# A routed feed-forward stage on Trainium2: slot numbers laid over all rows by SBUF-to-SBUF transfers, not by spread matmuls

### What is the reference?

```python
def _L0_ffn_ref(x, gate_w, ln_w, ln_b, fc1s, b1s, fc2s, b2s):
    xf = x.reshape(-1, d)                       # 1024 tokens x 128
    scores = softmax(xf @ gate_w.T, axis=-1)    # 8 experts
    vals, idx = top_k(scores.T, 128)            # each expert keeps 128 tokens
    y = layernorm(xf[flat_idx]) * ln_w + ln_b
    h = gelu(einsum('knd,nfd->knf', y, fc1s) + b1s)
    out = (einsum('knf,ndf->knd', h, fc2s) + b2s) * kept_w[..., None]
    return xf.at[flat_idx].add(out)             # scatter-add
```

### What was edited?

The slot numbers of a token are first copied 16 times by ScalarE (`screp`), so that turning them gives 16 equal rows for each expert, 128 in all. For each expert one transfer on SyncE's queue then reads its 16 rows (1024 bf16 numbers each) from SBUF and writes them 8 times, to all 128 rows of one of four buffers `slotb`. VectorE compares 1024 columns at once from there. The spread matmuls, their selector `esel` and the clearing of `slotT` are gone. The second picks of VectorE move: the first two tiles ahead of the first compare, the others behind the low half.

```diff
@@ -62,6 +62,7 @@
 ROUND_OF = {blk: r for r, parts in enumerate(ROUNDS) for _, _, blk in parts}
 RING = 8
 
+LAID = 4
 RESIDUAL_ROUNDS = (5, 6)
 SECOND_PICKS = {0: (0, 2), 1: (2, 5), 2: (5, T)}
 VGROUPS = ((0, 4), (4, HBLK))
@@ -166,10 +167,11 @@
 
         arena_c = sb("arena_c", [P, 8192])
         vraw, vaug, pT = lay(arena_c, ([P, HBLK, D], [P, B, 2, 12, 32], [P, RING, S]))
-        ygT, hid, aff, left, wsel, wrow, slotT, sm = lay(arena_c, (
+        ygT, hid, aff, left, wsel, wrow, slotT, sm, slotb = lay(arena_c, (
             [P, E0 * P], [P, 2, FT, P], [P, T, E1], [P, T, E1], [P, T, E1],
-            [P, E0 * P // 2], [P, T * P // 2], [P, T, SK]))
+            [P, E0 * P // 2], [P, T * P // 2], [P, T, SK], [P, LAID * T * P // 2]))
         slotT = slotT.bitcast(BF16)
+        slotb = slotb.bitcast(BF16).rearrange("p (r c) -> p r c", r=LAID)
         wrow = wrow.bitcast(BF16)
         screp, = lay(arena_c, ([P, T, E0, P // E0],))
         arena_d = sb("arena_d", [P, E0 * F0])
@@ -242,7 +244,6 @@
         sc3 = sb("sc3", [P, T, 4 * E0], BF16)
         screst = sb("screst", [P, T, E0])
         wslot = sb("wslot", [P, E0])
-        esel = osb[:, :].bitcast(BF16)
 
         negmax = sb("negmax", [P, T])
         negb = sb("negb", [P, T])
@@ -265,7 +266,7 @@
         pad_zero ones_ready x1_ready x1T_psum x1T_ready logit_psum lgsub_ready lgexp_ready sc_ready screp_ready gatec_ready srep_psum srep_ready
         signs_ready count_ready ok_ready nok_psum delta_ready prefix_ready cand_ready thr_psum gteq_ready pre_psum above_ready slot_ready
         cleared gsum_psum gsum_ready pick_ready yh_ready ylo_ready res_ready gath_psum ygT_ready wrow_psum wrow_ready w_psum w_ready
-        esel_ready slotT_psum slotT_ready slotb_psum fc1_psum hid_ready schi_ready screst_ready sclo_ready
+        sreps_ready slotT_psum slotT_ready fc1_psum hid_ready schi_ready screst_ready sclo_ready
         fc2_psum ohi_ready olo_ready pickT_ready scat_psum scT_ready back_psum x2_ready
         shift_ready y3a_ready y3b_ready s1_psum maskneg_ready cmat_ready centred_psum centred_ready negmax_ready p1_ready srec_ready p1T_psum p1T_ready
         cw_psum cw_ready r1_psum r1_ready o1_psum x3_ready y3_ready y3T_psum y3T_ready y3hi_ready y3lo_ready
@@ -303,7 +304,9 @@
             return bank[:, (3, 4, 7, 7)[g], 0:B * SK]
 
 
-        SLOT_BANKS = (5, 1)
+        def spread_count(e):
+            return laid_count(QUADS - 1 - (e + 1) % 2) + 16 * (e // 2 + 1)
+
         ROW_BANKS = (4, 0)
 
         def second_bank(e):
@@ -352,6 +355,14 @@
             sp.dma_start(fc2[:, :, :, :], fc2_d).then_inc(L["fc2"], 16)
             for n in range(3):
                 sp.dma_start(rec[:, n, :], rec_d[n]).then_inc(Z["rec_ready%d" % n], 16)
+            sp.wait_ge(Z["slotT_ready"], 2)
+            for e in range(E0):
+                if e >= 2:
+                    sp.wait_ge(Z["laid%d" % (e % 2)], spread_count(e - 2))
+                if e >= LAID:
+                    sp.wait_ge(Z["pickT_ready"], e - LAID + 1)
+                own = slotT[e * P // E0:(e + 1) * P // E0, None, :]
+                sp.dma_start(slotb[:, e % LAID, :], own.broadcast_to([P // E0, E0, T * P])).then_inc(Z["laid%d" % (e % 2)], 16)
             for n in range(3, PAIRS):
                 sp.wait_ge(Z["split_ready"], n - 2)
                 sp.dma_start(rec[:, n % 3, :], rec_d[n]).then_inc(Z["rec_ready%d" % (n % 3)], 16)
@@ -461,8 +472,6 @@
             pool.tensor_copy(yhi[:, :, :], xn[:, :, :]).then_inc(Z["yh_ready"], 1)
             pool.wait_ge(Z["shift_ready"], 4)
             tokens(res, 1, rplus, shift, "res_ready")
-            pool.tensor_copy(esel[:, :].rearrange("p (e j) -> p e j", e=E0), ident[:, 0:E0, None].broadcast_to([P, E0, P]))\
-                .then_inc(Z["esel_ready"], 1)
             pool.wait_ge(Z["yh_ready"], T + 1)
             pool.tensor_tensor(ylo[:, :, :], xn[:, :, :], f32(yhi[:, :, :]), ALU.subtract).then_inc(Z["ylo_ready"], 1)
             pool.wait_ge(Z["schi_ready"], 1)
@@ -473,7 +482,6 @@
             pool.wait_ge(Z["sclo_ready"], 2)
             pool.tensor_tensor(sc3[:, :, 2 * E0:3 * E0], screst[:, :, :], sc3[:, :, E0:2 * E0], ALU.subtract)\
                 .then_inc(Z["sclo_ready"], 1)
-            pool.memset(slotT[:, :].bitcast(F32), 0.0).then_inc(Z["cleared"], 1)
 
             pool.wait_ge(Z["gath_psum"], 2)
             pool.wait_ge(Z["wrow_psum"], 2)
@@ -803,9 +811,9 @@
                                   slot[:, t, g * n:(g + 1) * n, None].broadcast_to([P, n, P]), ALU.is_equal)\
                     .then_inc(Z["pick_ready"], 1)
 
-            def pick_turned(e, b):
-                dve.wait_ge(Z["slotb_psum"], 2 * e + b + 1)
-                dve.tensor_scalar(pickT[:, e, b * S:(b + 1) * S], bank[:, SLOT_BANKS[b], :], const("row"), None, ALU.is_equal)\
+            def pick_turned(e):
+                dve.wait_ge(Z["laid%d" % (e % 2)], spread_count(e))
+                dve.tensor_scalar(pickT[:, e, :], slotb[:, e % LAID, :], const("row"), None, ALU.is_equal)\
                     .then_inc(Z["pickT_ready"], 1)
 
             def slot_scores(g):
@@ -821,18 +829,18 @@
 
             for t in range(T):
                 picks(0, t)
-            pick_turned(0, 0)
-            pick_turned(0, 1)
+            for t in range(*SECOND_PICKS[0]):
+                picks(1, t)
+            pick_turned(0)
             for e in range(E0):
                 if e in (0, E0 // 2 + 1):
                     slot_scores(2 * e // E0)
                 if e + 1 < E0:
-                    pick_turned(e + 1, 0)
-                    pick_turned(e + 1, 1)
+                    pick_turned(e + 1)
                 if e:
                     low_out(e - 1)
-                for t in range(*SECOND_PICKS.get(e, (0, 0))):
-                    picks(1, t)
+                    for t in range(*SECOND_PICKS.get(e, (0, 0))):
+                        picks(1, t)
             low_out(E0 - 1)
 
             def spread(b):
@@ -1186,11 +1194,16 @@
 
             act.wait_ge(Z["warm_done"], 1)
             act.activation(warm[:, :], neghalf[:, 0:1], ACT.Gelu_apprx_tanh).then_inc(Z["warm_done"], 1)
+            def slots_spread(b):
+                ts = slice(b * TB, (b + 1) * TB)
+                act.copy(screp[:, ts], slot[:, ts, :, None].broadcast_to([P, TB, E0, P // E0])).then_inc(Z["sreps_ready"], 1)
+
+            act.wait_ge(Z["slot_ready"], 1)
+            for b in range(B):
+                slots_spread(b)
             for b in range(B):
                 act.wait_ge(Z["slotT_psum"], b + 1)
-                if b == 0:
-                    act.wait_ge(Z["cleared"], 2)
-                act.copy(slotT[0:E0, b * S:(b + 1) * S], bank[0:E0, 3 + b, :]).then_inc(Z["slotT_ready"], 1)
+                act.copy(slotT[:, b * S:(b + 1) * S], bank[:, 3 + b, :]).then_inc(Z["slotT_ready"], 1)
 
             def gathered(g):
 
@@ -1758,8 +1771,9 @@
             pe.wait_ge(Z["slot_ready"], 1)
 
             def slots_turned(b):
-                for i in range(TB):
-                    ins = turn(bank[0:E0, 3 + b, i * P:(i + 1) * P], slot[:, b * TB + i, :])
+                pe.wait_ge(Z["sreps_ready"], b + 1)
+                for i in range(TB):
+                    ins = turn(bank[:, 3 + b, i * P:(i + 1) * P], screp[:, b * TB + i].rearrange("p e j -> p (e j)"))
                 ins.then_inc(Z["slotT_psum"], 1)
 
             slots_turned(0)
@@ -1783,6 +1797,8 @@
                 n = E0 // 2
                 if g:
                     pe.wait_ge(Z["ygT_ready"], 4)
+                else:
+                    pe.wait_ge(Z["slotT_ready"], B)
                 for t in range(T):
                     j = t % 4
                     upper = pick[:, t, g * n:(g + 1) * n, :].rearrange("p e s -> p (e s)").bitcast(BF16)[:, 1::2]
@@ -1798,15 +1814,6 @@
                     ins = pe.matmul(bank[:, ROW_BANKS[g], j:j + 1], wrow[:, e * P:(e + 1) * P],
                                     const("esel").bitcast(BF16)[:, 2 * e + 1:2 * e + 2], start=True, stop=True)
                 ins.then_inc(Z["w_psum"], 1)
-
-            def slots_of(e, b):
-
-                pe.wait_ge(Z["slotT_ready"], b + 1)
-                pe.wait_ge(Z["esel_ready"], 1)
-                if e:
-                    pe.wait_ge(Z["pickT_ready"], 2 * e + b - 1)
-                pe.matmul(bank[:, SLOT_BANKS[b], :], esel[:, e * P:(e + 1) * P], slotT[:, b * S:(b + 1) * S],
-                          start=True, stop=True).then_inc(Z["slotb_psum"], 1)
 
             def first_layer(e):
                 pe.wait_ge(Z["ygT_ready"], 1 + (e > 0) + (e >= E0 // 2) + (e > E0 // 2))
@@ -1833,7 +1840,7 @@
             def scatter(e):
 
                 pe.wait_ge(Z["olo_ready"], e + 1)
-                pe.wait_ge(Z["pickT_ready"], 2 * (e + 1))
+                pe.wait_ge(Z["pickT_ready"], e + 1)
                 for b in range(B):
                     cs = slice(b * S, (b + 1) * S)
```

(8 more changed lines are left out.)

### Where does the old version spend its time?

The page is one execution under the profiler, slowest core; times in us unless marked ns, Lnnn a source line. Parts: engine busy times, 40 slices in busy tenths (PEclk is TensorE's granted clock), DMA queues, the critical chain, the costliest instruction groups (busy, mean ns, idle before and its releaser), DMA issues.

```text
span 238.3 us, 3709 instructions
## 1 busy us (share of the span) xinstructions
PE 220.3 (92%) x1208; PEld 154.3 (65%) x1216; DVE 172.0 (72%) x431; ACT 126.9 (53%) x262; POOL 89.2 (37%) x136
## 2 busy tenths in 40 slices
PE   8879998999998779998999998998999999999993
PEld 3346544654565246686788967665888888888861
DVE  2689776662388878795451798888888888888873
ACT  2426557678523452532535675975545455454551
POOL 5235998020849800000680303243533543453000
PEclk9999999999999999999999999999999999999998
DMA  6416769100000000000051000000113112200002
GB/s 224 131 44 182 274 138 368 71 0 0 4 0 0 0 1 3 0 3 0 13 166 46 0 3 1 0 0 0 47 45 88 45 50 68 64 0 0 3 0 88
DMA packets 6152, 12.92 MB, mean 54 GB/s; under 512 B 1139, under 2 KB 2259, under 8 KB 5878
## 3 DMA queue, kind: packets, MB, share of 16 engines
q1 hardware_dynamic: 5302, 11.91, 16.2%
q10 hardware_dynamic: 832, 0.78, 1.1%
HBM read 10.78 MB, written 0.52 MB: 47 GB/s over the span
## 4 chain that ended last, share of the span: by engine, by line
PE 73%; DVE 15%; ACT 5%; issue 3%; DMA 1%; POOL 1%; DVEq 0%; another core or an unknown queue 0%; ACTq 0%; POOLq 0%
PE bank L1979 6%; PE bank L1983 6%; PE bank L1980 6%; PE bank L1342 6%; PE bank L1482 5%; PE bank L1468 5%; PE bank L1423 4%; PE bank L1829 3%; PE bank L2016 3%; PE bank L2013 3%; PE bank L1816 3%; DVE att L746 3%; PE bank L2014 3%; PE bank L1994 3%; DVE smax L599 2%
## 5 line engine op out<-in xcount | busy, mean ns | idle before, releaser
L1280 ACT ACTIVATE arena_d<-bank,bias 128x512 f32<-128x512 f32 x34 | 23.4, 687 | 31.1 <-PE bank L1983 31.1
L935 DVE SCALAR_TENSOR_TENSOR arena_d<-bank,bias,arena_d 128x512 f32<-128x512 f32 x34 | 25.4, 750 | 10.2 <-ACT arena_d L1280 10.1
L599 DVE TENSOR_REDUCE smax<-bank 128x3 f32<-128x462 f32 (+2 forms) x44 | 25.2, 620 | 8.4 <-PE bank L1423 8.3
L1101 ACT ACTIVATE arena_c<-bank 128x512 f32<-128x512 f32 x40 | 22.6, 598 | 10.2 <-PE bank L1482 5.3
L1979 PE MATMUL bank<-arena_b 128*128 128x512 f32 x68 | 27.0, 397 | 0.4 <-DVE arena_d L946 0.4
L1983 PE MATMUL bank<-arena_b 128*128 128x512 f32 x68 | 26.6, 392 | 0.0
L1980 PE MATMUL bank<-arena_b 128*128 128x512 f32 x68 | 26.5, 389 | 0.0
L494 POOL CAST arena_b<-rec 128x512 fp32r<-128x512 f32 x17 | 13.4, 788 | 28.5 <-PE bank L2016 28.5
L946 DVE TENSOR_TENSOR arena_d<-arena_d,bank 128x512 f32<-128x512 f32 x32 | 21.8, 682 | 0.6 <-PE bank L1994 0.3
L1287 ACT CAST arena_a<-arena_d 128x512 fp32r<-128x512 f32 x34 | 20.8, 611 | 2.0 <-DVE arena_d L946 2.0
L953 DVE TENSOR_TENSOR arena_a<-arena_d,arena_a 128x512 fp32r<-128x512 f32 x30 | 21.0, 700 | 0.7 <-ACT arena_a L1287 0.7
(11 more groups left out here) (262 smaller groups left out, 485.2 us busy)
## 6 DMA issues: line engine op xcount, KB each, us to landing
rec<-in_rec SPq DMA_DIRECT2D x17, 257.0 KB, 2.7
arena_d<-in_fc SPq DMA_DIRECT2D x1, 2048.0 KB, 8.8
fc<-in_fc SPq DMA_DIRECT2D x1, 2048.0 KB, 7.7
arena_a<-yhi SPq DMA_DIRECT2D x14, 64.0 KB, 2.0
x<-in_x SPq DMA_DIRECT2D x2, 256.0 KB, 4.3
out<-x SPq DMA_DIRECT2D x2, 256.0 KB, 2.0
arena_a<-ylo SPq DMA_DIRECT2D x7, 64.0 KB, 2.0
pack<-in_pack ACTq DMA_DIRECT2D x1, 382.0 KB, 5.0
```

What stands on the lines that cost most here:

```text
L599: dve.tensor_reduce(dst, src, AX.X, ALU.max).then_inc(Z["max_done"], 1)
L935: dve.scalar_tensor_tensor(to[:, k % 2, :], bank[:, 2 + k % 2, :], bias[:, u % SPLITS, 1:2], sil[:, k % 2, :], ALU.add, ALU.mult).then_inc ...
L1101: act.activation(pT[:, n % RING, :], bank[:, 3 + n % 2, :], ACT.Exp, scale=float(DH) ** -0.5)\
L1280: act.activation(sil[:, k % 2, :], bank[:, k % 2, :], f, bias=bias[:, STEPS[k][0] % SPLITS, 0:1])\
```

### What were the times without the change?

| | |
|---|---|
| median of 3 runs | 239.96 us (239.8 to 240.47) |
| the profiled execution | 240.11 us, its span in the trace 238.3 us |
| TensorE (PE) busy | 220.3 us, 92% of the span |
| VectorE (DVE) busy | 172.0 us, 72% |
| ScalarE (ACT) busy | 126.9 us, 53% |
| GpSimd (POOL) busy | 89.2 us, 37% |
| chain that ended last | PE 73%, DVE 15%, ACT 5% |
| mean granted TensorE clock | 0.997 of full speed |

### What was predicted before the run?

TensorE was taken to bound the changed stage. Gains of 1.1 us (expert 0), 1.35 us (experts 3 to 5) and 0.4 us (last two pairs), together 2.85, less 0.2 for small waits, gave 237.3 us, range 236.2 to 239.4.

### What happened to the run time?

New time over old: 0.9948, so faster.

| | before | after |
|---|---|---|
| median | 239.88 us (4 runs, 239.76 to 240.47) | 238.68 us (4 runs, 238.64 to 238.96) |
| span of the profiled execution | 238.3 us | 237.0 us |
| PE busy | 220.3 us | 218.8 us |
| DVE busy | 172.0 us | 167.5 us |

The ratio of after to before is 0.9948, 95% interval 0.993 to 0.9966: 1.2 us faster. The time lies in the range that was given (236.2 to 239.4 us), but of the 2.7 us that were forecast only 1.2 came.

What follows compares the result with a forecast made beforehand.

Steps and rivals of the forecast that it cites:

- TensorE bounds the stage: From 90 to 131 us the chain is almost wholly TensorE's matmuls; taking out sixteen spread matmuls saves 2.85 us together.
- Without the spread ahead of expert 0's second layer: Expert 0's second-layer work, waiting until 101.36 us for compares and spread, waits only for its Gelu (100.25): 1.1 us gained.
- The spread pairs for experts 3 to 5: These pairs (0.43, 0.38, 0.54 us) lie between matmuls whose operands are long ready; removing them gains 1.35 us.
- the last two pairs: About 0.4 us each, they also hide the scatter's wait for the low half; each gives back 0.2: 0.4 us.
- ScalarE's copies and the later turning: Two added copies fall into ScalarE's idle time; turning starts some 0.6 us later, but the gather there waits for VectorE's picks.
- a compare of 1024 columns: VectorE's compares stay in one piece of 1024, each taking at most the 1.42 us of the former pair.
- A transfer lands in about 3.2 us: First transfer, issued near 94.3 us, lands near 97.5; its compare ends before VectorE's next scores are there (99.2).
- 0.2 us is enough for small waits: Deduction of 0.2 us from the summed gain for new small waits.
- The way to the other side: Reading 16 rows makes transfers take 8 us, holding VectorE's scores and low halves; kernel near 243 us; slower given 0.13.

### Why the forecast had the direction and missed the size

The main cause: the spread matmuls taken off TensorE's chain were worth 2.8 us of the stage, but half of it was lost again, because the third transfer came too late and VectorE's fixed order put the low half of expert 0's output, the part that VectorE writes and the scatter needs, behind it. Each transfer of 256 KB took 4.4 us; the third was issued only when the first had landed, and landed at 103.22 us. VectorE then took the compare that needed it (0.75 us) and only then the low half, for which TensorE stood idle for 1.12 us ahead of its scatter. With those two operations of VectorE exchanged, and nothing else, the stage from the slot numbers to the mask matmuls fell from 37.50 to 36.11 us; with no transfers at all it was 36.10 us. So this one wait of 1.12 us, with a restart of TensorE behind it (its next matmul took 0.50 us on the chain instead of 0.23), is the 1.4 us that is missing: the stage could gain 2.8 us and gained 1.42.

Point by point:

- *TensorE bounds the stage, and spread matmuls taken out shorten the chain.* Right. Where the wait is taken away, the chain is shorter by what the removed matmuls were worth: the stage took 38.92 us before and 36.1 in each of four kernels (low half ahead of the compare, no transfers, four transfers open at once, source rows eight apart).
- *Without the spread ahead of expert 0's second layer it comes 1.1 us earlier.* Right. It came 10.19 us after the slot numbers before (91.22 to 101.41 us), and 9.12 us with each transfer's source rows eight apart (90.97 to 100.09): 1.07 us.
- *The spread pairs for experts 3 to 5 give back their whole 1.35 us; the last two pairs, which hide a wait of the scatter, 0.2 us each.* The sum held, the parts only nearly. From expert 0's second layer to expert 3's the same two kernels differ by 1.23 us (101.41 to 116.45 against 100.09 to 113.90), and from there to the mask by 0.54 us instead of 0.4. That the two misses cancel is luck. Expert 5's pair of 0.54 us gave back some 0.35: without it the scatter's first matmul takes 0.43 us on the chain, where it took 0.24 behind the pair. The reading that the last pairs hide a wait of the scatter held: in the changed kernel its first matmul behind the last one removed takes 0.45 us on the chain (at 120.53), as it took before where there was no spread (124.93).
- *ScalarE's copies and the later turning cost nothing, and a compare of 1024 columns takes at most 1.42 us.* Right. The gather, paced by VectorE's picks, began its last pair of matmuls 5.22 us after the slot numbers before (96.44 us) and 5.21 after (96.50), and the compare took 0.75 us.
- *A transfer lands in about 3.2 us, the first near 97.5 us, and 0.2 us is enough for small waits.* This is the step that failed, and its term was mis-sized. The first landed at 98.90 us, 4.4 us after its issue. That alone was harmless: its compare was done at 99.68 us, and the scores behind it were copied from 99.60 us as against 99.19 before, with the second layer waiting for the Gelu, as foreseen. What the sum never priced was the third transfer. The kernel issues it only when the first has landed, so it lands two transfer times after the first issue; by the forecast's own 3.2 us it would have come near 101 us and hidden, at 4.4 us it came at 103.22 and did not. Instead of 0.2 us the waits cost 1.4.
- *The way to the other side: 16 source rows make a transfer slow, and VectorE holds the low halves behind it.* This named the mechanism, with too high a price: 4.4 us for a transfer, not 8, and 1.4 us for the kernel, not some 6. A rate for so few rows would have had to be weighed in the sum and not only as an outside chance.

Why a transfer took 4.4 us is shown by a kernel that takes each expert's 16 rows eight apart: everything else alike, 3.0 us and 199 GB/s, where 16 neighbouring rows gave 97 GB/s. The Trainium skill, in "SBUF — State Buffer", section "Door 1: The DMA port swizzle", says that DMA bandwidth depends on how many of SBUF's 16 ports the rows reach, and its table puts rows 0 to 15 on four ports and every eighth row on eight. An estimate from the 436 GB/s that the same section of the Trainium skill gives for sixteen ports is 109 GB/s for four ports and 218 for eight; the traces, with 97 and 199, agree in ratio and lie a tenth below. By that table of the Trainium skill the rows of two neighbouring experts lie on different ports. This case's traces agree only in part: with the third and fourth transfer no longer held back, the open ones moved some 200 GB/s together from 98 us on, but from 96 to 98 us, with two already issued, 97 GB/s, and why stays open. That the gain comes from the ports was not tried apart from the place of the rows.

### What carries over to other kernels?

When work moves from a busy engine to transfers, price not the first transfer but the first one that must wait for another, and look up which instruction of an in-order engine stands behind its landing: here exchanging two operations shortened the stage as much as leaving the transfers out (36.11 and 36.10 us). If a transfer within SBUF reads few rows, try taking them from places apart (every eighth row here), or keep more transfers open, before paying for its time. A matmul taken out in front of a wait that it hid is worth only what is left of it: for the last two experts with a spread 0.27 us each of some 0.4 here.

### What was not expected of the hardware?

- The place of the source rows set the rate of a transfer within SBUF: 16 neighbours 97 GB/s, 16 rows eight apart 199 GB/s, both from 96 to 98 us, at a DMA busy share of 0.93 and 0.96. The busy share does not tell a slow transfer from a fast one.
- VectorE's compare with the row number took 0.75 us for 512 columns of 32 bits from PSUM and the same 0.75 us for 1024 columns of bf16 from SBUF.
- After an idle time of 1.12 us TensorE's first matmul of 512 columns took 0.50 us on the chain, the next ones 0.23, at a granted clock of 1.00 throughout. The matmul itself was hardly longer than without the idle time (0.50 and 0.48 us in the timelines): behind other matmuls a part of it overlaps them, after a wait all of it counts.
